# Where TensorE spreads the next state's B among the halves of an expert block

### What is the reference?

```python
def step(h, inp):
    dt_t, B_t, C_t, x_t = inp
    A_bar = jnp.exp(dt_t[..., None] * A[None, :, None, :])
    h = A_bar * h + (dt_t * x_t)[..., None] * B_t[:, :, None, :]
    y_t = jnp.einsum('bhdn,bhn->bhd', h, C_t)
    return (h, y_t)
...
h = jnp.einsum('bsd,edf->bsef', x, w1) + b1
h = jax.nn.gelu(h, approximate=False)
expert_out = jnp.einsum('bsef,efd->bsed', h, w2) + b2
out = jnp.einsum('bse,bsed->bsd', gate_probs, expert_out)
...
xn = _layernorm(x, axis=-1)
s = _L1_attn_ref(xn, ...)
g = _silu(_L1_ffn_ref(xn, ...))
x = x + s * g
```

### What was edited?

In the loop over the states, `spread_b` of the next state moves from in front of all halves to behind the first one. A state without halves keeps its order. Only TensorE has stages that change places; the number of halves and all waits stay.

```diff
         go(("scan", t))
         if t > 0:
             go(("m", t - 1), ("sum", t - 1))
+        halves(min(1, int(PACE[t])))
         if t + 1 < B * NS:
             go(("spread_b", t + 1))
-        halves(int(PACE[t]))
+        halves(max(0, int(PACE[t]) - 1))
         if at[0] == 2 * limit[0]:
             half()
         go(("spread_c", t))
```

### Where does the old version spend its time?

The page is one execution under the profiler, slowest core; times in us unless marked ns, Lnnn a source line. Parts: engine busy times, 40 slices in busy tenths (PEclk is TensorE's granted clock), DMA queues, the critical chain, the costliest instruction groups (busy, mean ns, idle before and its releaser), DMA issues.

```text
span 898.1 us, 13589 instructions
## 1 busy us (share of the span) xinstructions
PE 668.0 (74%) x3700; PEld 548.9 (61%) x3700; DVE 626.7 (70%) x1363; ACT 480.5 (54%) x1047; POOL 474.8 (53%) x405
## 2 busy tenths in 40 slices
PE   3898996795899998556634699997889898935211
PEld 2797996694788987433411388886778677712001
DVE  4553642356768765769999788797546777799795
ACT  1545443456676664464431765737466767664223
POOL 2374455250032467667767526767235536778771
PEclk9899999799899999675556699999989899965555
DMA  5234565554577651132214645665856576423112
GB/s 160 91 117 149 168 215 177 193 184 136 171 234 207 193 181 41 44 84 85 70 44 122 211 118 174 191 209 180 234 160 197 174 217 206 143 76 99 47 41 58
DMA packets 87874, 130.26 MB, mean 145 GB/s; under 512 B 12533, under 2 KB 63606, under 8 KB 87799
## 3 DMA queue, kind: packets, MB, share of 16 engines
q1 hardware_dynamic: 54786, 95.03, 35.3%
q10 hardware_dynamic: 24820, 17.58, 6.1%
q0 software_dynamic: 8192, 16.79, 5.9%
HBM read 83.21 MB, written 29.36 MB: 125 GB/s over the span
## 4 chain that ended last, share of the span: by engine, by line
PE 34%; POOL 25%; issue 18%; DVE 11%; ACT 7%; DMA 3%; SPq 1%; ACTq 0%; DVEq 0%; POOLq 0%
PE PH L757 12%; PE PY L767 11%; POOL rows_in L1147 10%; POOL y L1180 6%; POOL xin L1169 5%; PE GX L682 2%; POOL nTs L1169 2%; DVE hb L1488 2%; PE PB L789 2%; PE PC L789 1%; DVE hb L1483 1%; ACT abar L1019 1%; ACT hid L938 1%; DMA bc<-hl 1%; PE GM L786 1%
## 5 line engine op out<-in xcount | busy, mean ns | idle before, releaser
L1180 POOL TENSOR_TENSOR y<-y,hb 128x512 f32<-128x512 f32 x120 | 155.4, 1295 | 194.8 <-DVE hb L1498 192.1
L938 ACT ACTIVATE hid<-PH,wst 128x256 f32<-128x256 f32 x368 | 152.1, 470 | 132.8 <-PE PH L757 130.9
L757 PE MATMUL PH<-xgT,wst 128*128 128x256 f32 x736 | 185.6, 398 | 17.1 <-ACT xgT L924 13.5
L767 PE MATMUL PY<-wst,hid 128*128 128x128 f32 x1472 | 188.9, 284 | 7.1 <-DVE yb L1401 6.0
L767 PEld LDWEIGHTS PY<-wst,hid 128*128 128x128 f32 x1472 | 184.5, 200 | 14.3 <-issue 6.1
L1147 POOL DMA_INDIRECT rows_in<-xr,slot x128 | 135.6, 1059 | 87.9 <-issue 68.6
L757 PEld LDWEIGHTS PH<-xgT,wst 128*128 128x128 f32 x736 | 141.5, 199 | 39.9 <-issue 21.3
L1488 DVE TENSOR_TENSOR_SCAN hb<-abar,hb 128x512 f32<-128x512 f32 x128 | 164.7, 1287 | 0.6
L789 PE MATMUL PB<-bc,pick 128*128 128x512 f32 x128 | 82.6, 645 | 90.0 <-DVE hb L1483 80.0
L1169 POOL DMA_INDIRECT xin<-rows_out,yslot x96 | 112.9, 1176 | 52.3 <-issue 42.8
L1401 DVE TENSOR_TENSOR yb<-PY,wst 128x256 f32<-128x256 f32 x92 | 38.8, 422 | 118.5 <-PE PY L767 118.0
(11 more groups left out here) (197 smaller groups left out, 1024.6 us busy)
## 6 DMA issues: line engine op xcount, KB each, us to landing
wst<-in_ew SPq DMA_DIRECT2D x92, 578.0 KB, 4.0
bc<-hl SPq DMA_DIRECT2D x128, 128.0 KB, 2.6
xg<-rows_in SPq DMA_DIRECT2D x92, 128.0 KB
rows_out<-yb ACTq DMA_DIRECT2D x92, 128.0 KB
rows_in<-zero SPq DMA_DIRECT2D x36, 128.0 KB, 5.7
rows_in<-xr,slot POOLq DMA_INDIRECT x128
xres<-in_x ACTq DMA_DIRECT2D x8, 256.0 KB, 3.0
x<-xres ACTq DMA_DIRECT2D x8, 256.0 KB, 2.4
```

The costliest lines, as they stand in the source:

```text
L757: last = pe.matmul(PH[h][:, i * BLOCK:(i + 1) * BLOCK], w_first(w, 2 * h + i), x, start=True, stop=True)
L767: last = pe.matmul(PY[:, j * P:(j + 1) * P], hid[m % 2][c][:, j * P:(j + 1) * P], w_second(w, c), start=c == 0, stop=c == C - 1)
L938: last = act.activation(hid[m % 2][c][:, :], PH[h][:, i * BLOCK:(i + 1) * BLOCK], ACT.Relu if layer0(m) or m not in ORD else ACT.Gelu, bia ...
L1180: pool.tensor_tensor(y[b % 2][:, :], y[b % 2][:, :], hb[t % HST][:, :], ALU.add).then_inc(y_sum, 1)
```

### What were the times without the change?

| What | us |
|---|---|
| median of 3 runs | 895.47 |
| the profiled execution's own time | 899.89 |
| its span | 898.1 |
| TensorE matmuls busy | 668.0 (74%) |
| VectorE busy | 626.7 (70%) |
| ScalarE busy | 480.5 (54%) |
| GpSimd busy | 474.8 (53%) |
| spread matmuls of B, 128 of them | 82.6 |
| spread matmuls of C, 128 of them | 69.0 |

### What was expected?

TensorE and VectorE were taken to wait on each other in every state. Of 20 us of waiting, 16 would be hidden and about half come back: about 8 us off 895.5, so 887 us, range 874 to 898.

### What happened to the run time?

The edit cost 1.4% of the run time.

The changed kernel took 908.83 us (median of 4 runs, 906.27 to 914.67); the kernel before, on the same chip, 895.36 us (893.97 to 897.64, 4 runs). The ratio is 1.0145, with a 95% interval of 1.0088 to 1.0202: slower by about 13 us.

What follows compares the result with a forecast made beforehand.

Steps and rivals of the forecast that it cites:

- TensorE's wait for VectorE's product could be hidden: In states with a half: 20 us of this wait lie there; 1.95 of each 2.4 us hidden makes 16 us.
- half of what is hidden, 8 us, would come back as waits for other engines: In the state loop: about half of the 16 us hidden returns as waits for GpSimd's sums and for VectorE.
- The way to the other side: First half stalling on its input holds the spread; a dozen stalls cost VectorE about 1 us each: 907 us; slower 0.17.
- a state without a half changes nothing: States without expert halves: no change, though 96.3 of the loop's 155.7 us TensorE idle time lie in stretches with few matmuls.

### Why was the prediction wrong?

Forecast were about 8 us less (887 us, range 874 to 898); measured were 13 us more. The main cause of the outcome, 895.36 to 908.83 us: in the 18 of the 128 states that have one half of expert work, that half now runs ahead of the spread of the next B. There TensorE begins the spread about a half (1.95 us) later, VectorE stands for it (18.4 us in these states against 2.5 before), and it had hardly another wait for TensorE in them that the new one could replace. From scan to scan these states took 87.7 us together instead of 71.7. All other steps together took 9.0 us less in this pair of executions, a gain that the repeated runs do not confirm. With the spread moved in the states with one half alone, the kernel was slower by 1.12% (interval 0.67 to 1.57), against 1.45% (0.88 to 2.02) for the whole change, and the 18 states took 87.6 us; with it moved in all other states alone, it took 0.9982 of the time before (0.9948 to 1.0016). With the inputs of the single half waited for ahead of the spread, but the half left behind it, the ratio was 1.0003 (0.9976 to 1.0030), so it is the run of the half and not a stall on its inputs. Whether the 0.3% between 1.12% and 1.45% is more than the width of the intervals stays open.

**That TensorE's wait for VectorE's product could be hidden: right, but far smaller than said.** The prediction took 20 us of the 80.0 us to lie in stretches with blocks, by giving this wait a third of TensorE's idle time there. Asked for by stretch, the trace of before has 2.0 and 4.6 us there, 6.6 in all, and 23.6 and 49.9 us where no blocks are. The change removed 6.0 of the 6.6. This term was three times too large (20 for 6.6 us), and the trace of before could have told it.

**That half of what is hidden, 8 us, would come back as waits for other engines: this is the step that failed.** It named GpSimd's sums and VectorE's load as the limits. What moving the spread does to VectorE, for whom B is the input of the next product, it counted only where a half stalls on its inputs, and put at nothing for a half that just runs. VectorE's wait for the spread grew from 6.2 to 39.5 us, by more than five times the 6.0 us that TensorE won. Against that stands its wait for the second product of a block, 83.0 to 61.6 us: 11.9 us more in all, where the prediction had 8 us coming back of 16 won. Where a state has two or more halves the two nearly cancel (moved there alone: 24.6 and 66.2, together 90.8 against 89.2 us before). VectorE had to stand in such a state in any case, a little later, for the second product; in the 28 of them that begin with an up half its wait for the spread went from 0.2 to 18.2 us with the whole change, and that for the second product from 36.8 to 18.3. Where a state has one half, only the first wait grows (moved there alone: 23.8 and 81.5, together 105.3 us).

**The way to the other side was seen at about the right time (907 us) with the wrong cause; that the times agree is luck.** It said that a first half that stalls on its own inputs holds the spread behind it, a dozen times for about a microsecond each. Such stalls are in the trace after: TensorE's wait for the copy of the gathered rows grew from 13.5 to 18.2 us, and the longest single wait of VectorE for the spread is 6.5 us. But with the spread moved only in states with several halves that begin with an up half, the kernel took 1.0008 of the time before (0.9978 to 1.0038): the 6.5 us lie in these states, and there the one wait only takes the other's place. What cost time were 18 states without such a second wait, at 0.9 us each on average.

**That a state without a half changes nothing: right.** The stretch of states 31 to 55 took 115.7 us in both traces, and states 108 to 127 took 86.6 and 86.3.

The mechanism behind the loss is plain program order. In one state with one half, the product that the spread must follow ended at 591.84 us of the changed kernel's span, 3.1 us before the half began, and still the spread ran after the half and its transposes. The Trainium skill states this order on the page "TensorE: Matmul & The Clock Gate", section "The mechanism": matmuls are "strict FIFO, no reordering". The trace agrees: the half began at 594.92 us, the transposes at 596.71, the spread at 596.84.

### What carries over to other kernels?

When a short producer on an in-order engine is moved behind bulk work, weigh both sides: the wait that the bulk work now fills, and the wait of the consumer who gets the producer's result later by the length of that work. Ask for the wait that is to be hidden by stretch and not over the loop: here 92% of it lay where no bulk work was to be had. And a move that is free where the consumer has to wait later in the same round anyway can cost up to the length of the bulk work where it has not (here 0.9 us a state on average, of 1.95), so try it by case before it is made a rule.

### What did the runs show of the hardware?

The same kernel differed by 1.5% from run to run, with TensorE's granted clock: over the 25 runs of the kernel before that the experiments share, the three at the lowest mean clock took 906.43 us (0.826), 903.35 (0.827) and 902.11 (0.829), the one at the highest 893.26 us (0.841). So a single execution can not settle a difference of some 10 us here; what settled it were the repeated runs, with the waits of the traces beside them. At a like clock the difference stays: with the spread moved in the states with one half alone, the two runs at 0.839 and 0.840 took 909.37 and 911.68 us, the four of the kernel before at 0.838 to 0.841 took 893.26 to 900.51.
